# Gating half of the first layer's expert inputs on ScalarE, and spreading the second layer's gates by DMA

## The chip, the cores and the metric

The kernel runs on the 8 cores of one Trainium2 chip. The batch of 16 sequences of 256 tokens is split over the cores: each core takes 2 sequences and computes everything for them, and the cores exchange nothing. The metric is the device time in microseconds of the slowest core.

## The reference, cut to what matters

The input `x` has 16 x 256 tokens of width 128. Six blocks follow one another, each adding to `x` from a layer norm of it:

```python
x = x + 0.5 * L0_ffn(layernorm(x));  x = x + L0_attn(layernorm(x));  x = x + 0.5 * L0_ffn(layernorm(x))
x = x + 0.5 * L1_ffn(layernorm(x));  x = x + L1_attn(layernorm(x));  x = x + 0.5 * L1_ffn(layernorm(x))

# L0_ffn: 8 experts of 512, top 2, and a shared one
out = sum(mlp(flat, w_fc[e], w_proj[e]) * combine[:, e]) + mlp(flat, shared)   # mlp = relu(x W)^2 V
# L1_ffn: 64 experts of 64, top 8, and a shared one
h = silu(einsum('td,edf->etf', xf, W_up));  y = einsum('etf,efd->etd', h, W_down)
out = silu(xf @ Ws_up) @ Ws_down + einsum('etd,te->td', y, cw)    # cw: 8 normalised sigmoids a token
```

Both attentions have 16 heads and a causal window of 64. All is fp32 for the caller.

## The kernel before, in words

Every engine's instructions are written out by hand in the order in which it runs them, with semaphores between engines; there is no planner. `PHASES` is F0, A0, F0, F1, A1, F1 (numbered 0 to 5). Each phase runs over two items, one item being one sequence of 256 tokens (two tiles of 128).

**Precision.** A product is made of three TensorE passes (`three`, L1259 to L1261): both factors are split into a rounded part ("hi") and the rest ("lo"), and hi*hi, hi*lo and lo*hi are added. So every weight piece and every activation needs a hi (a rounding copy) and a lo (a subtraction). Weights come in 768 column pieces into a ring of 4 stages (L523); the hi is made by GpSimd (L572) or ScalarE (L777), the lo by VectorE (L917). A new piece is loaded when the lo of the piece four before it is done.

**An F0 item** has 18 units of 512 hidden values (two chunks of 128 by 256 tokens). For each: TensorE makes the up product (6 matmuls), ScalarE the relu (L728) and the square (L736), GpSimd the hi of the result (L606), VectorE its lo (L1085), and 5 units later (`LAG`) TensorE the down product (6 matmuls). Experts are gated on their input: since relu squared is homogeneous, `xn` is multiplied by the square root of the gate (`gated_x`, GpSimd, L593), for experts 2q and 2q+1 of pair q, two tiles each, so 16 instructions an item. TensorE transposes the result (`turn_xe`, L1305), ScalarE takes the hi (L718) and VectorE the lo (L1078).

**An F1 item** has 17 units: unit 0 is the shared expert, unit c of 1 to 16 holds experts 4c-4 to 4c-1. Here the gate multiplies the hidden values: ScalarE makes the silu (L728) into `r_f`; TensorE spreads the gates of a unit's experts over the partitions with two bf16 matmuls into a bank of PSUM (`cb`, L1465), of gates in three bf16 parts (`parts`, L1060 to L1068, transposed by `turn_cw` at the start of the item, copied by ScalarE at L707); VectorE multiplies bank and `r_f` (`mult_of`, L1133); ScalarE makes the hi (L744); the lo is made by VectorE (L1085) or, for the units 6, 7, 9, 10, 11, 13, 14, 15 (`POOL_LO`), by GpSimd (L609). Rings: `r_f` and `h_f` hold 4 units, hi and lo 6.

**Routing** of an item is made while the item before it runs: layer norm (L942), transpose (L1266), logits (L1287), then steps of `gate0` (17) or `gate1` (14) on VectorE, put by `GATE_DVE` at units 11 to 15 of that item (17 to 21 of an attention item). `turn_cw` waits for the last step of `gate1`.

Each engine's `ffn_item` or `f0_item`, `f1_item` walks through the units in order; VectorE at unit c makes the weight pieces' lo of that step, the routing steps (`prepare`), then its work of units c and c-1.

Of the kernel before, what the change touches and what calls it, by code (L numbers as in the profile page):

```python
# [51 lines left out]
PIECE = 768  # L52
CPP = PIECE // 256
# [78 lines left out]
class Attention:  # L132
# [71 lines left out]
TURN_XE = {0: 0, 3: 1, 6: 2, 10: 3}  # L204

# [18 lines left out]
def route_kind(ph, nxt):  # L224
    return (PHASES[ph], PHASES[nxt[0]]) if is_ffn(nxt) else None

# [23 lines left out]
def build(nc, x_in, w0_in, router_in, wqkv_in, wout_in, w1_in, bias1_in, const_in, sel_in,  # L250
          wa1_in, bqk1_in, wo1_in, brow1_in, out):
    with ExitStack() as ctx:
# [40 lines left out]
        ident, mask, iota8 = consts[:, 0:P], consts[:, P:P + 320], consts[:, P + 320:P + 320 + E0]  # L293
# [35 lines left out]
        e_m, e_w, e_cw, e_r1, e_r2 = e_rep, e_sig, e_b, e_a, e_sig  # L329
# [9 lines left out]
        xelo = place("xelo", [P, 2, 2, N], F32R, r)  # L339
        hhi = place("hhi", [P, RING, 2 * N], F32R, region_d())  # L340
# [5 lines left out]
        cwt = place("cwt", [96, 2, 2, N], BF16, region_e())  # L346
# [23 lines left out]
        pt1 = place("pt1", [P, 4, 384], F32, ra)  # L370
        MASKEDS, PTS, PROBS = {"A0": masked0, "A1": masked1}, {"A0": pt0, "A1": pt1}, {"A0": probs0, "A1": probs1}
# [15 lines left out]
        def gate_bank(ph, it, c):  # L387

            return GATES[cb_done.at(ph, it, c - 1) % 3]
# [28 lines left out]
        gate_dve = Signal(sem("gate_dve"), F0=17, F1=14)  # L418
# [4 lines left out]
        cwt_ready = Signal(sem("cwt_ready"), F1=1)  # L423

# [7 lines left out]
        xe_ready = Signal(sem("xe_ready"), F0=E0)  # L432
# [3 lines left out]
        cb_done = Signal(sem("cb_done"), F1=NU1 - 1)  # L436
# [61 lines left out]
        P0 = add_pieces(w0_in, flat(w0hi), flat(w0lo), NC0 * 256, lambda n: (0, 0, -1 if n < STAGES else CPP * n // 2 - 4))  # L498
# [5 lines left out]
        BY_ACT = [i for i in range(*P1) if (i - P1[0]) % 2 == 0]  # L504

        def hi_split(i):

            if i in BY_ACT:
                return w_hi_by_act, BY_ACT.index(i) + 1
            return w_hi, i + 1 - sum(k < i for k in BY_ACT)  # L510

        block = ctx.enter_context(nc.Block())

        @block.sync
        def _(sp):
            xv = x_in.rearrange("b (u p) d -> p (b u) d", p=P)
            ov = out.rearrange("b (u p) d -> p (b u) d", p=P)
            def piece_in(i):
                dram, _, _, n = pieces[i]
                if i >= STAGES:  # L520

                    sp.wait_ge(w_lo, i - STAGES + 1)
                sp.dma_start(stage[:, i % STAGES, 0:n], dram).then_inc(dma_stage[i % STAGES], 16)  # L523


            sp.dma_start(x[:, 0:BT, :], xv[:, 0:BT, :]).then_inc(dma_x[0], 16)
            sp.dma_start(consts[:], const_in).then_inc(dma_ident, 16)
            piece_in(0)
            sp.dma_start(router[:], router_in).then_inc(dma_router, 16)
            for i in range(1, STAGES):  # L530
                piece_in(i)
            sp.dma_start(x[:, BT:TILES, :], xv[:, BT:TILES, :]).then_inc(dma_x[1], 16)
            for i in range(STAGES, P0[1]):
                piece_in(i)
            sp.dma_start(wout[:], wout_in.rearrange("(c p) d -> p c d", p=P)).then_inc(dma_const, 16)
            sp.dma_start(ident_b[:], sel_in[:, 2048:2176]).then_inc(dma_const, 16)
            sp.dma_start(e_bias[:], bias1_in.rearrange("(a e) -> a e", a=1).broadcast_to([P, E1])).then_inc(dma_const, 16)
            sp.dma_start(sel[:], sel_in[0:96, 0:2048].rearrange("p (c k) -> p c k", c=16)).then_inc(dma_const, 16)
            for i in range(P0[1], len(pieces)):
# [6 lines left out]
            sp.dma_start(brow1[:], brow1_in).then_inc(dma_a1, 16)  # L546
            for b in range(BATCHES):

                sp.wait_ge(x_added.sem, x_added.at(LAST, b, 1))
                sp.dma_start(ov[:, BT * b:BT * b + BT, :], x[:, BT * b:BT * b + BT, :]).then_inc(dma_out, 16)  # L550
            sp.wait_ge(dma_out, 16 * BATCHES)

        @block.gpsimd
        def _(pool):
# [56 lines left out]
            def ffn_item(ph, it):  # L611
                nxt = following(ph, it)
                for c in range(UNITS[PHASES[ph]]):
                    pieces_hi(ph, it, c)
                    if PHASES[ph] == "F0":
                        if c == 0 and it == 0:
                            gated_x(ph, it, 0, 0)
                            gated_x(ph, it, 0, 1)
                        if c in (0, 1, 2, 3, 6, 7):

                            gated_x(ph, it, (c + 6) // 4 if c > 1 else 1, c % 2)
                        if NU0 - 3 <= c < NU0 - 1 and it == 0:
                            gated_x(ph, 1, 0, c - (NU0 - 3))
# [57 lines left out]
        def _(act):  # L681
# [22 lines left out]
            def cwt_of(ph, it):  # L704

                act.wait_ge(cw_turned.sem, cw_turned.at(ph, it, 1))
                nc.scalar.activation(cwt[:, it, :, :].rearrange("p h n -> p (h n)"),  # L707
                                     bank[MISC][0:96, 0:N].bitcast(BF16), ACT.Copy).then_inc(cwt_ready.sem, 1)

# [59 lines left out]
            def pieces_hi(ph, it, step):  # L769

                for i in piece_at.get((ph, it, step), ()):
                    if i in BY_ACT:
                        _, hi, _, n = pieces[i]
                        act.wait_ge(dma_stage[i % STAGES], 16 * (i // STAGES + 1))

                        act.wait_ge(y_done.sem, y_done.at(2, 0, 0))
                        nc.scalar.activation(hi, stage[:, i % STAGES, 0:n], ACT.Copy).then_inc(w_hi_by_act, 1)  # L777

            def f0_item(ph, it):
                for c in range(NU0):  # L780
# [115 lines left out]
            xt_hi_of(0, 0, MISC)  # L896
            gate_act_of(0, 0)
# [10 lines left out]
        def _(dve):  # L908
            def pieces_lo(ph, it, step):

                for i in piece_at.get((ph, it, step - (2 if PHASES[ph] == "F1" else 0)), ()):
                    piece_lo(i)
# [105 lines left out]
            def gate1(ph, it, k):  # L1018
# [4 lines left out]
                elif k == 5:  # L1023
                    dve.wait_ge(gate_sig.sem, gate_sig.at(ph, it, 1))
                elif k == 10:

                    if cw_turned.past(ph, it, 0):
                        dve.wait_ge(cw_turned.sem, cw_turned.at(ph, it, 0))
                if step.past(ph, it, k - 1):
# [92 lines left out]
            def mult_of(ph, it, c):  # L1122
# [105 lines left out]
            xn_of(0, 0)  # L1228
            dve.wait_ge(dma_ident, 16)
# [7 lines left out]
            xt_lo_of(0, 0, MISC)  # L1237

# [17 lines left out]
        def _(pe):  # L1256
# [34 lines left out]
            def turn_xe(ph, it, q):  # L1291
                pe.wait_ge(xe_ready.sem, xe_ready.at(ph, it, 2 * q + 2))
# [94 lines left out]
            def tail(ph, it):  # L1387
# [81 lines left out]
            def f1_item(ph, it):  # L1469
# [4 lines left out]
                for c in range(NU1):  # L1474
                    if is_ffn(prv) or c >= len(A_UPS[PHASES[prv[0]]]):
                        up_of_tokens(ph, it, c)
                    if c >= 2:
                        cb(ph, it, c - 1)
                    elif c == 0 and is_ffn(prv) and PHASES[prv[0]] == "F1":
                        cb(*prv, NU1 - 1)  # L1480
# [25 lines left out]
            def job_bank(ph, a, it, name, i):  # L1506
# [7 lines left out]
                elif PHASES[ph - 1] == "F1":  # L1514

                    c = max(c for c in range(1, NU1) if gate_bank(ph - 1, 1, c) == b)
# [240 lines left out]
```

## Time and profile before

| | |
|---|---|
| time, median of 3 runs | 424.91 us (424.51 to 426.05) |
| the profiled execution | 424.17 us, its span 422.2 us (slowest of 8 cores, 417.9 to 422.2) |
| TensorE, VectorE, ScalarE, GpSimd busy | 362.4, 298.8, 284.0, 235.9 us |
| mean TensorE clock granted | 0.963 to 0.980 of full |
| moved by DMA | 13.80 MB |

The span runs from the first to the last instruction of the core; the 2 us between it and the time lie around it. PE is TensorE's matmuls, PEld its weight loads, DVE VectorE, ACT ScalarE, POOL GpSimd, SP the queue that issues DMAs. In this execution the first F0 phase takes the span's 10 to 86 us, the first attention 86 to 157, the second F0 phase 157 to 228, the first F1 phase 228 to 297, the second attention up to 353, the last F1 phase to the end.

### The profile page before, as it was taken

How to read it: one execution, taken by the hardware profiler on the slowest of the kernel's cores; microseconds unless marked ns; L12 is line 12 of the kernel's file. 1: busy time of each engine (PE TensorE's matmuls, PEld its weight loads, DVE VectorE, ACT ScalarE, POOL GpSimd, SP SyncE). 2: the span in 40 equal slices, each digit the busy share in tenths (PEclk: the TensorE clock that was granted, in tenths of full speed). 3: DMA queues.
4: the chain of work that ended last, by engine and by line, in shares of the span. 5: the costliest groups of instructions: out<-in, count | busy, mean ns of one | idle time of the engine just before them, and what ended most of it. 6: DMA issues, size and time to landing. Idle time of an engine off the chain costs nothing.

```text
span 422.2 us, 8610 instructions; the slowest of 8 cores (417.9 to 422.2 us)
## 1 busy us (share of the span) xinstructions
PE 362.4 (86%) x2868; PEld 318.9 (76%) x2868; DVE 298.8 (71%) x882; ACT 284.0 (67%) x671; POOL 235.9 (56%) x351
## 2 busy tenths in 40 slices
PE   1386879999999978896997998999989989898996
PEld 1286868997776757795997987989756657797995
DVE  3678967947646573897699688674768876868753
ACT  1366567758878455883888666766778967676773
POOL 3899799924434346969873064235557751134053
PEclk9999999999999999997898999899969999999999
DMA  7626402100000000222110100000000000000000
GB/s 190 149 87 187 131 2 74 47 31 2 2 2 4 0 2 3 74 77 68 45 57 1 28 1 2 2 0 2 2 2 0 3 2 2 1 2 0 14 2 13
DMA packets 7853, 13.80 MB, mean 33 GB/s; under 512 B 1313, under 2 KB 4130, under 8 KB 7810
## 3 DMA queue, kind: packets, MB, share of 16 engines
q1 hardware_dynamic: 7810, 13.26, 11.4%
q8 instruction: 23, 0.38, 0.3%
q14 instruction: 20, 0.16, 0.1%
HBM read 12.99 MB, written 0.26 MB: 31 GB/s over the span
## 4 chain that ended last, share of the span: by engine, by line
PE 42%; POOL 20%; DVE 19%; issue 12%; ACT 4%; DMA 1%; SPq 0%; DVEq 0%; POOLq 0%; ACTq 0%
PE bank L1259 9%; PE bank L1260 8%; PE bank L1261 8%; POOL xe L593 7%; POOL hhi L606 7%; PE bank L1594 4%; DVE hlo L1085 3%; DVE h_f L1133 3%; PE bank L1617 3%; PE bank L1465 2%; POOL w0hi L572 2%; PE bank L1583 2%; DVE xn L942 2%; PE bank L1560 2%; DVE masked L1162 2%
## 5 line engine op out<-in xcount | busy, mean ns | idle before, releaser
L728 ACT ACTIVATE r_f<-bank 128x512 f32<-128x512 f32 (+1 forms) x140 | 82.2, 587 | 29.6 <-PE bank L1261 28.0
L1085 DVE TENSOR_TENSOR hlo<-h_f,hhi 128x512 fp32r<-128x512 f32 (+1 forms) x108 | 84.3, 794 | 13.0 <-POOL hhi L606 10.9
L666 POOL TENSOR_SCALAR probs<-probs,rsums 128x128 f32<-128x128 f32 (+1 forms) x128 | 51.1, 412 | 44.1 <-DVE rsums L1176 43.8
L609 POOL TENSOR_TENSOR hlo<-h_f,hhi 128x512 fp32r<-128x512 f32 x32 | 42.1, 1320 | 50.4 <-ACT hhi L744 50.4
L1133 DVE TENSOR_TENSOR h_f<-bank,r_f 128x512 f32<-128x512 f32 x64 | 43.9, 689 | 34.8 <-PE bank L1465 31.8
L826 ACT ACTIVATE probs<-masked,negmax 128x128 f32<-128x128 f32 (+1 forms) x128 | 53.5, 421 | 19.1 <-DVE negmax L1162 18.6
L744 ACT ACTIVATE hhi<-h_f 128x512 fp32r<-128x512 f32 (+1 forms) x68 | 42.0, 618 | 34.8 <-DVE h_f L1133 33.9
L606 POOL TENSOR_SCALAR hhi<-h_f 128x512 fp32r<-128x512 f32 x72 | 54.4, 762 | 14.6 <-ACT h_f L736 14.4
L1162 DVE CUSTOM_DVE_ANT_0 masked<-bank,consts 128x128 f32<-128x128 f32 (+1 forms) x128 | 36.0, 319 | 34.6 <-PE bank L1585 34.1
L736 ACT ACTIVATE h_f<-r_f 128x512 f32<-128x512 f32 x72 | 45.4, 632 | 5.5 <-DVE hlo L1085 3.9
L593 POOL TENSOR_SCALAR xe<-xn,gate 128x128 f32<-128x128 f32 x64 | 45.1, 715 | 2.1 <-DVE gate L1015 2.1
L1259 PE MATMUL bank<-xehi,w0hi 128*128 128x256 f32 x128 | 38.8, 303 | 7.8 <-DVE xelo L1078 5.3
L1259 PE MATMUL bank<-hhi,w0hi 128*128 128x256 f32 x144 | 43.0, 299 | 0.6 <-ACT acc_sb L693 0.6
L1259 PE MATMUL bank<-hhi,w1hi 128*128 128x256 f32 x132 | 42.1, 319 | 0.8 <-ACT acc_sb L693 0.8
L1260 PE MATMUL bank<-hlo,w0hi 128*128 128x256 f32 x144 | 41.2, 286 | 0.0
L1259 PE MATMUL bank<-xthi,w1hi 128*128 128x256 f32 x132 | 39.3, 298 | 2.1 <-DVE w1lo L917 2.1
L1261 PE MATMUL bank<-hhi,w0lo 128*128 128x256 f32 x144 | 41.1, 286 | 0.0
L1260 PE MATMUL bank<-xtlo,w1hi 128*128 128x256 f32 x132 | 38.0, 288 | 0.0
L1261 PE MATMUL bank<-xthi,w1lo 128*128 128x256 f32 x132 | 37.8, 286 | 0.0
L577 POOL TENSOR_TENSOR rstd<-var,nhalf 128x2 f32<-128x2 f32 x12 | 9.5, 792 | 50.5 <-DVE var L937 50.5
L1260 PE MATMUL bank<-hlo,w1hi 128*128 128x256 f32 x132 | 36.8, 279 | 0.0
L1261 PE MATMUL bank<-hhi,w1lo 128*128 128x256 f32 x132 | 36.8, 279 | 0.0
(162 smaller groups left out, 1072.2 us busy)
## 6 DMA issues: line engine op xcount, KB each, us to landing
stage<-in_w SPq DMA_DIRECT2D x23, 384.0 KB, 3.2
stage<-in_wqkv SPq DMA_DIRECT2D x4, 384.0 KB, 3.7
wout<-in_wout SPq DMA_DIRECT2D x1, 512.0 KB, 5.1
sel<-in_sel SPq DMA_DIRECT2D x1, 384.0 KB, 6.3
stage<-in_wa SPq DMA_DIRECT2D x1, 384.0 KB, 3.2
x<-in_x SPq DMA_DIRECT2D x2, 128.0 KB, 5.0
wo<-in_wo SPq DMA_DIRECT2D x1, 256.0 KB
out<-x SPq DMA_DIRECT2D x2, 128.0 KB, 2.2
```

What stands on the lines that cost most here:

```text
L593: ins = nc.gpsimd.tensor_scalar(xe[:, q % 2, e, j, :], xn[:, it, j, :], gate[:, it, j, 2 * q + e:2 * q + e + 1], 1.0, ALU.mult, ALU.mult)
L606: nc.gpsimd.tensor_scalar(hi, h, 1.0, 1.0, ALU.mult, ALU.mult).then_inc(hi_made.by(g), 1)
L666: ins = nc.gpsimd.tensor_scalar(p, p, rsums[:, u % PR, t:t + 1], 1.0, ALU.mult, ALU.mult)
L728: nc.scalar.activation(r_f[:, g % RR, 0:n], bank[g % UPB][:, 0:n], func).then_inc(act_made.by(g), 1)
L736: nc.scalar.activation(h_f[:, g % HR, :], r_f[:, g % RR, :], ACT.Square).then_inc(h_made.by(g), 1)
L826: ins = nc.scalar.activation(dst, src, ACT.Exp, bias=negmax[:, u % PR, t:t + 1], scale=-1.0, accum_out=sums[:, u % PR, t:t + 1])
L1085: nc.vector.tensor_tensor(hlo[:, g % RING, 0:n], h_f[:, g % HR, 0:n], hhi[:, g % RING, 0:n].bitcast(F32), ALU.subtract).then_inc(lo_made.b ...
L1133: ins = nc.vector.tensor_tensor(h, bank[gate_bank(ph, it, c)][:], r, ALU.mult)
L1162: ins = nc.vector.tensor_tensor_reduce(out=MASKEDS[a.kind][:, u % MASKED_BUFS, cols], in0=bank[u % 2][:, cols], in1=mask[:, cols], scale=- ...
L1259: nc.tensor.matmul(o, whi, vhi, start=start, stop=False)
L1260: nc.tensor.matmul(o, whi, vlo, start=False, stop=False)
L1261: return nc.tensor.matmul(o, wlo, vhi, start=False, stop=stop)
```

## The change

In F0, `gated_x` is split: GpSimd gates `xn` for expert 2q of a pair (8 instructions an item) and ScalarE for expert 2q+1 (8 `activation` Identity instructions with the gate as scale). The order by unit is in `GATED_X`. `turn_xe` waits for both.

The hi of the first layer's weight pieces 0, 2, 5, 8 and 11 moves from GpSimd to ScalarE (`BY_ACT`); hi's of pieces 4 to 11 come one unit earlier, and VectorE makes a piece's lo two units after its hi in every phase (in F0 it was the same unit). At the very start the constants are cut in two DMAs, the router is loaded ahead of the weights, and the lo of the transposed tokens is made ahead of the router's split.

In F1, TensorE spreads the gates of units 1 to 6 only. For units 7 to 16 (`SPREAD_UNITS`) the fp32 gates are reordered by VectorE (step 15 of `gate1`, two copies), transposed by two more matmuls in `turn_cw`, copied by ScalarE to `cw_rows` (64 x 256), written to DRAM by the SP queue, and read back by one broadcasting DMA a unit: 4 rows of 256 tokens to 128 partitions, even partitions two of them, odd ones the other two, 256 KB in SBUF, in a ring of 7 buffers. A buffer is filled again when `h_f` of 7 spread units before has been made into a hi. VectorE's product of these units reads the buffer in SBUF instead of the bank in PSUM. The F1 weights are reordered on the host to fit. `step 15` lies at unit 15 (14, 20) of the item before.

```diff
+BY_PE = 6
+SPREAD_BUFS = 7
+SPREAD_UNITS = range(BY_PE + 1, NU1)
+GATED_X = ((0, 0), (1, 1), (3, 2), (7, 3))
...
-        P0 = add_pieces(w0_in, ..., lambda n: (0, 0, -1 if n < STAGES else CPP * n // 2 - 4))
+        P0 = add_pieces(w0_in, ..., lambda n: (0, 0, -1 if n < STAGES else CPP * n // 2 - 5))
-        BY_ACT = [i for i in range(*P1) if (i - P1[0]) % 2 == 0]
+        BY_ACT = [0, 2, 5, 8, 11] + [i for i in range(*P1) if (i - P1[0]) % 2 == 0]
...
             # sync
+            def rows_out(ph, it):
+                n = rows_ready.at(ph, it, 0)
+                sp.wait_ge(rows_ready.sem, n + 1)
+                sp.dma_start(rows_dram[n].rearrange("u s a t -> (u s a) t"), cw_rows[:]).then_inc(dma_rows, 16)
+                sp.wait_ge(dma_rows, 16 * (n + 1))
+            def spread_in(ph, it, units):
+                for c in units:
+                    n = spread_unit(ph, it, c)
+                    if n >= SPREAD_BUFS:
+                        sp.wait_ge(*h_made.at(unit_of_spread(n - SPREAD_BUFS)))
+                    src = rows_dram[rows_ready.at(ph, it, 0), c - 1].rearrange("s a t -> s (a t)").unsqueeze(0)
+                    sp.dma_start(spreads[n % SPREAD_BUFS][:], src.broadcast_to([64, 2, 2 * N])).then_inc(
+                        dma_spread[n % SPREAD_BUFS], 16)
...
             # scalar
             def cwt_of(ph, it):
                 act.wait_ge(cw_turned.sem, cw_turned.at(ph, it, 1))
+                nc.scalar.activation(cw_rows[:], bank[MISC][0:E1, N:2 * N], ACT.Copy).then_inc(rows_ready.sem, 1)
                 nc.scalar.activation(cwt[...], bank[MISC][0:96, 0:N].bitcast(BF16), ACT.Copy).then_inc(cwt_ready.sem, 1)
+            def gated_x(ph, it, q):
+                act.wait_ge(gate_dve.sem, gate_dve.at(ph, it, gate_dve.per["F0"]))
+                if xe_turned.past(ph, it, q - 1):
+                    act.wait_ge(xe_turned.sem, xe_turned.at(ph, it, q - 1))
+                for j in range(BT):
+                    ins = nc.scalar.activation(xe[:, q % 2, 1, j, :], xn[:, it, j, :], ACT.Identity,
+                                               scale=gate[:, it, j, 2 * q + 1:2 * q + 2])
+                ins.then_inc(xe_by_act.sem, 1)
...
             # vector
-                for i in piece_at.get((ph, it, step - (2 if PHASES[ph] == "F1" else 0)), ()):
+                for i in piece_at.get((ph, it, step - 2 if step >= 2 else -2), ()):
...
+                elif k == 15:
+                    for j in range(BT):
+                        ins = nc.vector.tensor_copy(e_mixed[:, j, :].rearrange("p (u s a) -> p u a s", s=2, a=2),
+                                                    e_cw[:, j, :].rearrange("p (u a s) -> p u a s", a=2, s=2))
...
+                elif c in SPREAD_UNITS:
+                    m = spread_unit(ph, it, c)
+                    dve.wait_ge(dma_spread[m % SPREAD_BUFS], 16 * (m // SPREAD_BUFS + 1))
+                    ins = nc.vector.tensor_tensor(h, spreads[m % SPREAD_BUFS][:], r, ALU.mult)
...
             # tensor
-                    if c >= 2:
+                    if 2 <= c <= BY_PE + 1:
                         cb(ph, it, c - 1)
```

## Rows read from the trace of the kernel before

**Rows 1.** The page: busy time of the span, the chain that ended last, DMA issues.

```profile
PE 362.4 (86%) x2868; PEld 318.9 (76%) x2868; DVE 298.8 (71%) x882; ACT 284.0 (67%) x671; POOL 235.9 (56%) x351
...
PE 42%; POOL 20%; DVE 19%; issue 12%; ACT 4%; DMA 1%; SPq 0%; DVEq 0%; POOLq 0%; ACTq 0%
...
stage<-in_w SPq DMA_DIRECT2D x23, 384.0 KB, 3.2
```

**Rows 2.** Stretches: length; PE, PEld, DVE, ACT, POOL busy; granted clock; DMA share; GB/s.

```profile
16.00:55.00 39.00, 27.57 (x202) 26.00 (x202) 31.38 (x59) 21.51 (x39) 35.44 (x42) 1.00 0.47 128
55.00:86.00 31.00, 27.49 (x223) 26.26 (x224) 23.81 (x34) 22.78 (x41) 30.13 (x40) 1.00 0.17 51
157.00:192.00 35.00, 29.22 (x240) 27.62 (x236) 25.54 (x59) 25.77 (x46) 26.47 (x38) 1.00 0.15 46
192.00:229.00 37.00, 31.52 (x237) 30.68 (x237) 30.01 (x54) 27.70 (x48) 29.20 (x40) 0.91 0.16 49
...
368.00:389.00 21.00, 18.29 (x156) 17.20 (x154) 15.82 (x36) 14.28 (x26) 9.71 (x8) 1.00 0.00 1
...
399.00:417.00 18.00, 18.00 (x155) 17.37 (x154) 10.10 (x15) 11.82 (x20) 10.38 (x8) 1.00 0.00 1
```

**Rows 3.** Groups of 16 to 86 us: count, busy us, mean ns, idle before.

```profile
L606 POOL TENSOR_SCALAR hhi<-h_f 128x512 fp32r<-128x512 f32 x34 | 26.2, 779 | 0.4 <-ACT h_f L736 0.4
L593 POOL TENSOR_SCALAR xe<-xn,gate 128x128 f32<-128x128 f32 x32 | 23.1, 733 | 1.1 <-DVE gate L1015 1.1
...
L572 POOL TENSOR_SCALAR w0hi<-stage 128x768 fp32r<-128x768 f32 x8 | 10.1, 1257 | 0.0
```

**Rows 4.** Single lines over the whole span: duration in ns, least, median, most.

```profile
L593 POOL TENSOR_SCALAR xe<-xn,gate x64: 362/372/1790, 16.1 to 213.0; 128x128 f32<-128x128 f32 x64
...
L606 POOL TENSOR_SCALAR hhi<-h_f x72: 610/618/1322, 19.6 to 228.1; 128x512 fp32r<-128x512 f32 x72
...
L917 DVE TENSOR_TENSOR w0lo<-stage,w0hi x12: 944/952/1358, 9.1 to 47.8; 128x768 fp32r<-128x768 f32 x12
```

**Rows 5.** Timeline (start us, us): VectorE and GpSimd meeting in F1.

```profile
400.15 1.30 POOL L609 TENSOR_TENSOR hlo<-h_f,hhi 128x512 fp32r<-128x512 f32 x1 [10.60 <-ACT hhi L744]
400.35 0.69 DVE L1133 TENSOR_TENSOR h_f<-bank,r_f 128x512 f32<-128x512 f32 x1 [0.34 <-PE bank L1465]
...
414.85 1.30 POOL L609 TENSOR_TENSOR hlo<-h_f,hhi 128x512 fp32r<-128x512 f32 x1 [0.34 <-ACT hhi L744]
415.73 0.98 DVE L1085 TENSOR_TENSOR hlo<-h_f,hhi 128x512 fp32r<-128x512 f32 x1 [0.70 <-ACT hhi L744]
```

**Rows 6.** Timeline of VectorE and TensorE where F1 begins.

```profile
227.10 1.36 DVE L917 TENSOR_TENSOR w1lo<-stage,w1hi 128x768 fp32r<-128x768 f32 x1
228.51 0.38 PE L1259 MATMUL bank<-xthi,w1hi 128*128 128x256 f32 x1 [2.12 <-DVE w1lo L917]
...
229.52 2.49 DVE L1085 TENSOR_TENSOR hlo<-h_f,hhi 128x512 fp32r<-128x512 f32 x4
```

**Rows 7.** Timeline of TensorE around the spreading matmuls of the last item.

```profile
409.62 0.39 PE L1465 MATMUL bank<-cwt,sel 96*128 96x256 bf16 x2
409.77 0.36 PE L1259 MATMUL bank<-hhi,w1hi 128*128 128x256 f32 x1
409.97 0.28 PE L1260 MATMUL bank<-hlo,w1hi 128*128 128x256 f32 x1
...
411.25 0.39 PE L1465 MATMUL bank<-cwt,sel 96*128 96x256 bf16 x2
```

**Rows 8.** Timeline of TensorE: the gates' transpose before the last item.

```profile
385.71 0.42 PE L1314 MATMUL bank<-ident_b,parts 128*96 128x128 bf16 x4 [1.35 <-DVE parts L1068]
```

**Rows 9.** Timeline of the start: first transpose of gated tokens.

```profile
18.96 1.12 PE L1305 MATMUL bank<-consts,xe 128*128 128x128 f32 x4 [4.80 <-POOL xe L593]
```

**Rows 10.** ScalarE on small tiles, whole span, least, median, most ns.

```profile
L702 ACT ACTIVATE e_sig<-e_a x4: 309/310/312, 221.2 to 377.7; 128x128 f32<-128x128 f32 x4
...
L826 ACT ACTIVATE probs<-masked,negmax x128: 386/424/463, 96.5 to 347.4; 128x128 f32<-128x128 f32 x64, 128x192 f32<-128x192 f32 x64
```

More of the change, by code:

```diff
@@ L225, in route_kind, with gated_at @@
     return (PHASES[ph], PHASES[nxt[0]]) if is_ffn(nxt) else None
+def gated_at(it, c):
+    jobs = [(it, q) for when, q in GATED_X if when == c and (q or it == 0)]
+    return jobs + ([(1, 0)] if it == 0 and c == NU0 - 3 else [])
 def late(u, lag, ph, it):
@@ L250, in build @@
 def build(nc, x_in, w0_in, router_in, wqkv_in, wout_in, w1_in, bias1_in, const_in, sel_in,
-          wa1_in, bqk1_in, wo1_in, brow1_in, out):
+          wa1_in, bqk1_in, wo1_in, brow1_in, rows_dram, out):
     with ExitStack() as ctx:
@@ L339, in build @@
         xelo = place("xelo", [P, 2, 2, N], F32R, r)
+        r = region_c()
+        r["byte"] += RR * 2 * N * 4
+        spreads = [place(f"spread{i}", [P, 2 * N], F32, r) for i in range(4)]
         hhi = place("hhi", [P, RING, 2 * N], F32R, region_d())
@@ L345, in build @@
         pt0 = place("pt0", [P, 4, 384], F32, region_d())
-        cwt = place("cwt", [96, 2, 2, N], BF16, region_e())
+        r = region_e()
+        cwt = place("cwt", [96, 2, 2, N], BF16, r)
+        cw_rows = place("cw_rows", [E1, N], F32, r)
         rb = region_b()
@@ L370, in build @@
         pt1 = place("pt1", [P, 4, 384], F32, ra)
+        spreads += [place(f"spread{i}", [P, 2 * N], F32, ra) for i in range(4, SPREAD_BUFS)]
         MASKEDS, PTS, PROBS = {"A0": masked0, "A1": masked1}, {"A0": pt0, "A1": pt1}, {"A0": probs0, "A1": probs1}
@@ L387, in gate_bank, with spread_unit @@
         def gate_bank(ph, it, c):
-            return GATES[cb_done.at(ph, it, c - 1) % 3]
+            return GATES[(BY_PE * it + c - 1 + (2 if ph == LAST else 0)) % 3]
+        def spread_unit(ph, it, c):
+            return (sum(kind == "F1" for kind in PHASES[:ph]) * BATCHES + it) * len(SPREAD_UNITS) + c - SPREAD_UNITS[0]
         dma_ident = sem("dma_ident")
@@ L423, in build @@
         cwt_ready = Signal(sem("cwt_ready"), F1=1)
+        rows_ready = Signal(sem("rows_ready"), F1=1)
+        dma_rows = sem("dma_rows")
+        dma_spread = [sem(f"dma_spread{i}") for i in range(SPREAD_BUFS)]
         up_done = Signal(sem("up_done"), **UNITS)
@@ L510, in hi_split, with unit_of_spread @@
             return w_hi, i + 1 - sum(k < i for k in BY_ACT)
+        def unit_of_spread(n):
+            i, c = divmod(n, len(SPREAD_UNITS))
+            ph = [q for q, kind in enumerate(PHASES) if kind == "F1"][i // BATCHES]
+            return slot(ph, i % BATCHES, SPREAD_UNITS[c])
         block = ctx.enter_context(nc.Block())
@@ L526, in _ @@
             sp.dma_start(x[:, 0:BT, :], xv[:, 0:BT, :]).then_inc(dma_x[0], 16)
-            sp.dma_start(consts[:], const_in).then_inc(dma_ident, 16)
-            piece_in(0)
+            sp.dma_start(consts[:, 0:P + E0], const_in[:, 0:P + E0]).then_inc(dma_ident, 16)
             sp.dma_start(router[:], router_in).then_inc(dma_router, 16)
-            for i in range(1, STAGES):
+            for i in range(STAGES):
                 piece_in(i)
             sp.dma_start(x[:, BT:TILES, :], xv[:, BT:TILES, :]).then_inc(dma_x[1], 16)
+            sp.dma_start(consts[:, P + E0:P + E0 + 320], const_in[:, P + E0:P + E0 + 320]).then_inc(dma_const, 16)
             for i in range(STAGES, P0[1]):
@@ L546, in _ @@
             sp.dma_start(brow1[:], brow1_in).then_inc(dma_a1, 16)
+            spread_in(3, 0, SPREAD_UNITS[4:])
+            for ph, it in ((3, 1), (5, 0), (5, 1)):
+                rows_out(ph, it)
+                spread_in(ph, it, SPREAD_UNITS)
             for b in range(BATCHES):
@@ L615, in ffn_item @@
                     if PHASES[ph] == "F0":
[L616 to L623, printed above, removed]
+                        for item, q in gated_at(it, c):
+                            gated_x(ph, item, q)
                     if c == 6 and (ph, it) == (3, 0):
@@ L786, in f0_item @@
                     square_of(ph, it, c)
+                    if (ph, it, c) == (0, 0, 0):
+                        gated_x(ph, it, 0)
                     if (ph, it, c) == (0, 0, 1):
                         xe_hi_of(ph, it, 0)
+                    for item, q in gated_at(it, c):
+                        if (ph, item, q) != (0, 0, 0) and (item, q) != (0, 0):
+                            gated_x(ph, item, q)
                     prepare(ph, it, c)
@@ L896, in _ @@
             xt_hi_of(0, 0, MISC)
+            pieces_hi(0, 0, -1)
             gate_act_of(0, 0)
@@ L1310, in turn_cw @@
                 pe.wait_ge(gate_dve.sem, gate_dve.at(ph, it, gate_dve.per["F1"]))
+                for j in range(BT):
+                    nc.tensor.transpose(bank[MISC][0:E1, N + j * P:N + (j + 1) * P],
+                                        e_mixed[:, j, :], ident)
                 turned = bank[MISC][0:96, 0:N].bitcast(BF16)
@@ L1514, in job_bank @@
                 elif PHASES[ph - 1] == "F1":
-                    c = max(c for c in range(1, NU1) if gate_bank(ph - 1, 1, c) == b)
+                    c = max(c for c in range(1, BY_PE + 1) if gate_bank(ph - 1, 1, c) == b)
                     pe.wait_ge(*h_made.at(slot(ph - 1, 1, c)))
@@ L1694 @@
     proj1 = np.concatenate([f32("L1_ffn_Ws_down"), pad.T, down1.reshape(E1 * FF1, D)], axis=0).T
-    w1 = chunks(np.ascontiguousarray(fc1), np.ascontiguousarray(proj1))
+    order = np.arange((1 + E1 // 2) * P).reshape(-1, 2, FF1)
+    order = np.concatenate([order[0].reshape(-1), order[1:].transpose(0, 2, 1).reshape(-1)])
+    w1 = chunks(np.ascontiguousarray(fc1[order]), np.ascontiguousarray(proj1[:, order]))
     wq, bq = f32("L1_attn_Wq").reshape(D, KV1, 4, 1, DH1), f32("L1_attn_bq").reshape(KV1, 4, 1, DH1)
@@ L1730 @@
         for part in range(3):
-            sel[part * 32 + 2 * j, j, 0:64] = 1
-            sel[part * 32 + 2 * j + 1, j, 64:128] = 1
+            sel[part * 32 + 2 * j, j, 0::2] = 1
+            sel[part * 32 + 2 * j + 1, j, 1::2] = 1
     sel[:, 16, :] = np.eye(P)
@@ L1746 @@
            for n, a in arrays.items()]
+    rows_dram = nc.dram_tensor("rows", (4, 16, 2, 2, N), F32, kind="Internal").ap()
     out = nc.dram_tensor("out_0", arrays["x"].shape, F32, kind="ExternalOutput").ap()
-    build(nc, *aps, out)
+    build(nc, *aps, rows_dram, out)
     x = f32("L0_attn_x")
```

52 lines of the change are left out of this document (28 added, 24 removed), and 6 rows, old and new, of the table GATE_DVE.

## The prediction

> **What bounds the kernel now.** I read the page first: TensorE is busy 86% of the span, yet it makes up only 42% of the chain that ended last; GpSimd and VectorE, busy less, make up 39% [rows 1]. So the bound changes with the stage, and the stretches come next. In the F0 phases GpSimd is busy 35.4 of 39 us, 30.1 of 31, 26.5 of 35 and 29.2 of 37 [rows 2], while TensorE has slack: 27.6 of 39 in the first of them. In the last F1 item TensorE is busy all 18 of 18 us, VectorE 10.1, GpSimd 10.4 [rows 2].
>
> Is GpSimd slow, or held up? The groups of 16 to 86 us give the gating a mean of 733 ns and the hi copy 779 ns [rows 3]; over the span the least and median of the two are 362 and 372, 610 and 618 [rows 4]. Half of GpSimd's time in F0 is waiting inside an instruction. For whom, the timeline of F1 shows: VectorE's lo of the last unit, two inputs in SBUF, is issued at 415.73 while GpSimd's lo runs from 414.85 to 416.15, and ends at 416.71, 0.56 us after GpSimd's end: it had not run before. VectorE's gate product, one input in PSUM, starts at 400.35 inside another GpSimd lo; it takes its usual 0.69 and the lo its usual 1.30 [rows 5]. So VectorE with two SBUF inputs and GpSimd exclude each other; VectorE with a PSUM input does not. I call the excluded time a hold.
>
> Holds of 16 to 86 us: 34 hi copies by 0.61 = 20.7; 32 gatings by 0.36 = 11.5; 12 piece hi's (the row's 8 and 4 of the attention weights; 768 wide against 512, so some 0.85) = 10.2; 32 lo's by 0.62 (2.49 for four) = 19.8; 14 piece lo's by 0.95 = 13.3 [rows 3, 4, 6]. That is 75 us of rows in 70 us (a row starts a little ahead of its hold). F0 is bound by this exclusion.
>
> **The change, part by part.**
>
> *F0 gating and piece hi's.* Per phase 16 gatings leave GpSimd: 16 x 0.36 = 5.8 us of holds. In the first phase the hi's of pieces 5, 8, 11 leave too, 3 x 0.85 = 2.5. So 8.3 and 5.8 us of holds go. ScalarE's gating has a pointer scale on 128 columns: below, the sigmoid without pointer on as many, 0.31; above, the exp with pointer bias, 0.39 [rows 10]. I take 0.36, nearer the upper one as both have the pointer: 16 x 0.36 = 5.8 us a phase (5.0 to 6.2), and 2.5 for pieces. ScalarE is then busy 44.3 + 8.3 = 52.6 of about 62 us in the first phase and 53.5 + 5.8 = 59 of about 67 in the second [rows 2]; TensorE 55 and 61 in the same times. With two more engines at 85 to 90%, not all holds come back as time: I take 80% of 8.3 = 6.7 and 75% of 5.8 = 4.3.
>
> *Start.* The first transpose of gated tokens starts at 18.96, after 4.8 us of waiting for gating [rows 9]: four gatings, the first held 1.79 us [rows 4]. Now two on GpSimd lie beside two on ScalarE (2 x 0.36 less), and the router no longer lands behind 384 KB of weights, so logits come some 0.6 earlier. Together 1.3 us. F0 and start: -12.3 us.
>
> *Later piece lo's.* The last F1 piece's lo moves from unit 15 to 17 on VectorE. Today TensorE waits 2.12 us for exactly this one at the start of F1 (228.51) [rows 6]. Two lo's by 0.62 and the last gate steps go ahead of it, and gate step 15 too: some 1.9 later, of which 0.5 is had back where TensorE then waited for the gates' parts. +1.4.
>
> *Spreading in F1, what it saves.* One `cb` takes TensorE 409.62 to 409.77, and the step after it is 0.20 instead of 0.116 ((411.25 - 409.97) / 11): 0.23 us a unit, period 1.63 [rows 7]. 40 units lose it: 9.3 us, if TensorE stays the bound.
>
> *What it costs.* VectorE's product of units 7 to 16 now has two SBUF inputs: a hold of 0.60 (as a lo) where 0.69 stood beside everything. Those are the units where GpSimd makes 7 of the 10 lo's at 1.30. From the product of unit 7 to the end of the last item: 10 products x 0.60, lo's of units 6 to 16: 8 on GpSimd x 1.30, 3 on VectorE x 0.62: 6.0 + 10.4 + 1.9 = 18.3 us of holds. Unit 7's product can start 0.34 sooner than at 400.35, as it no longer waits for `cb`, and the end was 416.71, 16.7 later [rows 5]. So the last item ends 1.6 later, TensorE's gain unused. Item by item (holds in the stretch of units 7 to 16, by the same count):
> - 368 to 389: VectorE's steps up to the gates' parts decide, since TensorE waits for them at 385.71 [rows 8]. 5.4 of product holds, less what VectorE idled for `cb` (a fair part of its 5.2 idle us [rows 2]), and step 15 (two small copies, 0.3 to 0.6): +1.3.
> - 244 to 266: the same, plus two attention pieces with hi and lo: +2.
> - 278 to 297: no gates of a next item, so TensorE is the bound today; it gains 2.3 and then meets the holds: -0.5.
> - 399 to 417: +1.6.
> - Starting each item: the copy to `cw_rows`, ahead of the gates' copy on ScalarE (0.3 to 0.4), and two transposes: +0.2 x 4 = +0.8.
>
> *DMA.* 256 KB a unit; a piece of 384 KB lands in 3.2 us [rows 1], and 16 to 55 us moved 128 GB/s at a DMA share of 0.47, so 128 to 272 GB/s when asked: 1 to 2 us each, against a unit of 1.4 to 1.6. Rows are ready some 1 us after an item's start, at most 3.2 to DRAM and 3.2 back: the first buffer is there by 7.4, and unit 7 needs it at 7 x 1.63 = 11.4 [rows 2, 7]. Hidden by units 0 to 6; I take nothing. Without that cover, each us late is a us of VectorE. SP has nothing queued behind them but the next rows and, in phase 3, four small attention loads needed later.
>
> Sum: -12.3 + 1.4 + 1.3 + 2 - 0.5 + 1.6 + 0.8 = -5.7, from the profiled 424.17 to 418.5; the median lies 0.7 above the profiled execution, so 419.2, which I give as 419.
>
> The Trainium skill, "SBUF — State Buffer", section "SBUF: two separate sides", says that VectorE and GpSimd share one pair of ports as an exclusive lock held for a whole instruction, taken by a VectorE operation with two SBUF inputs against any GpSimd operation that reads SBUF. By that rule, the trace agrees: 0.98 us against a hold of 0.56. Without the rule the F1 part would be -9.3 instead of about +5.
>
> **Rivals.**
> - *A. F1 gains too.* If VectorE's products slip in front of GpSimd's lo's (they are ready as soon as the silu is, not after `cb`), and GpSimd runs late within the 4 unit ring and 5 unit lag, TensorE's 9.3 shows by two thirds in three items. For: the lo's hold 12.3 of the last item's 16.7 us and leave 4.4. Against: the products need 6.0. The four items give -6.2 instead of +4.4: 408.6.
> - *B. Slower.* Place: units 7 to 16 of F1. If a product always queues behind the lo of the unit before, the chain product, hi (on ScalarE, taken as GpSimd's 0.62 for the size), GpSimd lo runs in series: 0.6 + 0.62 + 1.3 = 2.5 us a unit instead of 1.63. Seven units an item, four items: 28 x 0.87 = +24, with -12.3 + 2.2 of the rest: about 439. It decides from 10.1 / 28 = 0.36 us a unit on. Against: r_f of the next unit is ready before, and VectorE issues the next product while the hi is being made.
> - *C. ScalarE takes F0's gain.* It has the relu and square of each unit in order, and gating waits behind or ahead of them. If ScalarE (53 and 59 us busy) becomes the bound with its waits of 10 to 15% unmoved, F0 gives 5 and F1 still costs 6.6: 426.
> - *D. The spreads come late.* 64 partitions read the same 2 KB; no row shows such a transfer. At 3 us each, above my bound, the tenth is there at 7.4 + 27 = 34, where unit 16 wants it at 11.4 + 9 x 1.63 = 26: 8 us an item, over 440. I count it on B's side.
>
> **Chances and range.** Forecast 0.50, A 0.20, B and D 0.13, C 0.17. The forecast's own range is 414 to 423; with A and C the range is 406 to 428, leaving about 0.18 out. What a measurement can tell from no change is 0.5%, 2.1 us. Faster by more: A, most of the forecast, a little of C: 0.68. Within: 0.16. Slower: B, D and part of C: 0.16.
>
> **What would show it.** In the profile after: GpSimd's gating has 32 instructions with half the busy time and F0 phases end about 8 and 4 to 5 us shorter; the hi copy's mean falls toward 0.65. VectorE's product splits into 24 of 0.69 and 40 with a mean over 1 us where they meet GpSimd; GpSimd's lo keeps a mean above 1.3. The last item's units 7 to 16 have a period of 1.6 to 1.9, with TensorE waiting for VectorE's or GpSimd's lo, not busy 18 of 18. VectorE never waits for a spread's DMA. Wrong it would be if the product's mean stayed at 0.6 and the period fell to 1.41 (A), if it rose over 2.1 (B), if VectorE waited for DMA (D), or if ScalarE were busy over 95% in F0 (C).

## The result

The changed kernel takes 420.0 us (median of 3 runs, 419.01 to 420.05) against 424.9; the ratio is 0.988, with an interval of 0.985 to 0.991. A fourth execution, in which the cores of one die ran at a granted clock of 0.83 to 0.90, took 441.2 us; executions of that kind are left out of every median and comparison here. The forecast was 419, with 406 to 428 around it. The profiled execution of the changed kernel took 419.01 us, its span 417.2.

The page of the changed kernel (its slowest core, core 0): busy times, the chain that ended last, two kinds of DMA. They answer [rows 1].

```profile
PE 356.7 (85%) x2796; PEld 314.9 (75%) x2796; DVE 314.5 (75%) x890; ACT 294.6 (71%) x712; POOL 215.4 (52%) x314
...
PE 42%; DVE 23%; issue 14%; POOL 10%; ACT 7%; DMA 3%; SPq 1%; POOLq 0%; DVEq 0%; ACTq 0%
...
spread<-rows SPq DMA_DIRECT2D x40, 256.0 KB, 3.8
...
rows<-cw_rows SPq DMA_DIRECT2D x4, 64.0 KB, 1.9
```

GpSimd's share of the chain has halved, from 20 to 10%. VectorE has grown: 15.7 us more busy, with 8 more instructions. Some 10 us of it lie in the 40 products from the spread buffer: the page gives them 37.9 us, a mean of 967 ns, where 40 at the 0.69 of before would be 27.6. The marks in the table are the starts of the first relu or silu of each item; each number is the median over the 8 cores of the profiled execution.

| us | before | changed | difference |
|---|---|---|---|
| start, to the first relu | 11.7 | 11.1 | -0.6 |
| first F0 phase and first attention | 143.6 | 137.0 | -6.6 |
| second F0 phase, items 0 and 1 | 36.3 + 36.9 | 37.7 + 37.4 | +2.0 |
| first F1 phase, item 0 | 36.5 | 38.8 | +2.3 |
| its item 1 and the second attention | 87.1 | 85.5 | -1.6 |
| last F1 phase, item 0 | 35.5 | 35.9 | +0.4 |
| its item 1, to the end | 33.5 | 33.0 | -0.5 |

The whole gain lies in the first F0 phase: from the start of the relu of its last unit to the start of the second F0 phase, which is mostly the attention, it is 68.9 us in both kernels. The second F0 phase is 2.0 longer, and F1 costs 0.6 in all. All rows from here on, unless said otherwise, are of core 7, as those of before were.

Single lines of the changed kernel over the span (least, median, most ns): GpSimd's half of the gating, ScalarE's half, VectorE's product from the spread buffer, GpSimd's lo. The first answers [rows 4].

```profile
L644 POOL TENSOR_SCALAR xe<-xn,gate x32: 364/368/1788, 15.3 to 203.3; 128x128 f32<-128x128 f32 x32
...
L766 ACT ACTIVATE xe<-xn,gate x32: 385/390/405, 15.2 to 203.8; 128x128 f32<-128x128 f32 x32
...
L1206 DVE TENSOR_TENSOR h_f<-spread,r_f x40: 674/685/1787, 241.0 to 408.8; 128x512 f32<-128x512 f32 x40
...
L660 POOL TENSOR_TENSOR hlo<-h_f,hhi x32: 1260/1319/1752, 239.7 to 410.0; 128x512 fp32r<-128x512 f32 x32
```

The product takes 0.68 when nobody is in the way, as the one from PSUM did (0.69), but up to 1.79. What happens then stands in the timeline of its last item (start us, us), where groups of like instructions are merged; it answers [rows 5].

```profile
400.14 5.81 DVE L1206 TENSOR_TENSOR h_f<-spread,r_f 128x512 f32<-128x512 f32 x4
400.36 5.04 POOL L660 TENSOR_TENSOR hlo<-h_f,hhi 128x512 fp32r<-128x512 f32 x3 [1.29 <-ACT hhi L804]
...
408.28 3.40 POOL L660 TENSOR_TENSOR hlo<-h_f,hhi 128x512 fp32r<-128x512 f32 x2
408.79 1.76 DVE L1206 TENSOR_TENSOR h_f<-spread,r_f 128x512 f32<-128x512 f32 x1
...
411.25 0.99 DVE L1157 TENSOR_TENSOR hlo<-h_f,hhi 128x512 fp32r<-128x512 f32 x1 [0.70 <-ACT hhi L804]
```

Four products in 5.81 us beside three of GpSimd's lo's in 5.04: from 400.80 on each row lasts about as long as product and lo together, so one engine works while the other waits, in turns. Three lo's fill 5.04 us, 1.68 each where one alone takes 1.3, so a turn of both is 1.7 us. TensorE, whose own work is some 1.4 a unit (1.63 less the 0.23 of the spreading), is no longer the bound. Stretches (columns as in [rows 2]) show the same:

```profile
16.00:52.00 36.00, 29.23 (x212) 27.11 (x213) 30.07 (x60) 26.26 (x51) 27.60 (x34) 1.00 0.53 138
...
186.00:224.00 38.00, 29.94 (x234) 29.28 (x233) 33.13 (x62) 30.12 (x56) 23.16 (x30) 0.92 0.16 48
394.00:412.00 18.00, 16.56 (x136) 16.05 (x135) 16.95 (x15) 12.09 (x22) 13.35 (x8) 1.00 0.29 87
```

In 394 to 412 VectorE is busy 16.95 of 18 with 15 instructions, where before it was 10.10 with 15 [rows 2]. In the first F0 item GpSimd is down to 27.6 of 36, from 35.4 of 39; in the second phase's item 1 it is down to 23.2 of 38, and still that item is no shorter.

### The profile page after: what moved, and what is told of

Read it like the earlier page. It is cut to its first block, busy times and chain, and to the rows that moved or that the text cites. A ratio compares the mean times of both kernels' runs of the same rounds, so it can differ in the third digit from the quotient of the medians.

```text
span 417.2 us, 8541 instructions; the slowest of 8 cores (413.1 to 417.2 us)
## 1 busy us (share of the span) xinstructions
PE 356.7 (85%) x2796; PEld 314.9 (75%) x2796; DVE 314.5 (75%) x890; ACT 294.6 (71%) x712; POOL 215.4 (52%) x314
## 4 chain that ended last, share of the span: by engine, by line
PE 42%; DVE 23%; issue 14%; POOL 10%; ACT 7%; DMA 3%; SPq 1%; POOLq 0%; DVEq 0%; ACTq 0%
PE bank L1334 9%; PE bank L1336 8%; PE bank L1335 8%; DVE hlo L1157 5%; PE bank L1669 4%; POOL hhi L657 4%; DVE h_f L1206 3%; DMA stage<-in_w 3%; PE bank L1692 3%; POOL xe L644 2%; PE bank L1658 2%; PE bank L1635 2%; ACT r_f L788 2%; DVE masked L1238 2%; DVE h_f L1209 2%
## 5 line engine op out<-in xcount | busy, mean ns | idle before, releaser
L657 POOL TENSOR_SCALAR hhi<-h_f 128x512 fp32r<-128x512 f32 x72 | 60.1, 837 | 28.2 <-ACT h_f L796 27.1
L660 POOL TENSOR_TENSOR hlo<-h_f,hhi 128x512 fp32r<-128x512 f32 x32 | 46.3, 1456 | 45.1 <-ACT hhi L804 44.9
L1206 DVE TENSOR_TENSOR h_f<-spread,r_f 128x512 f32<-128x512 f32 x40 | 37.9, 967 | 5.9 <-ACT r_f L788 5.6
L1334 PE MATMUL bank<-hhi,w1hi 128*128 128x256 f32 x132 | 39.7, 301 | 2.6 <-POOL hlo L660 1.4
L628 POOL TENSOR_TENSOR rstd<-var,nhalf 128x2 f32<-128x2 f32 x12 | 10.5, 878 | 54.2 <-DVE var L1006 53.9
L1335 PE MATMUL bank<-xelo,w0hi 128*128 128x256 f32 x128 | 36.8, 288 | 0.0
```

The source lines that it names most:

```text
L657: nc.gpsimd.tensor_scalar(hi, h, 1.0, 1.0, ALU.mult, ALU.mult).then_inc(hi_made.by(g), 1)
L660: nc.gpsimd.tensor_tensor(lo, h, hi.bitcast(F32), ALU.subtract).then_inc(lo_made.by(g), 1)
L1206: ins = nc.vector.tensor_tensor(h, spreads[m % SPREAD_BUFS][:], r, ALU.mult)
L1334: nc.tensor.matmul(o, whi, vhi, start=start, stop=False)
L1335: nc.tensor.matmul(o, whi, vlo, start=False, stop=False)
```

## The experiments

**The parts, each alone.** Here is the first: the start's order, the gating on ScalarE, the moved hi's and lo's, and TensorE spreading all gates as before.

> The start's new order, the gating on ScalarE and the moved piece hi's and lo's, with TensorE still spreading all 16 units' gates. Theory (F0 and F1 parts add): the whole gain of the change comes from here, as the trace after shows the first F0 phase some 7 us shorter, the second some 1 longer; 418.5 to 420.5 us against 424.9. Rival (the first part gives little, F1's saving carries the change): 423 or more.

It took 418.25 us; ratio 0.9845, 0.983 to 0.986. This is 0.25 us under the theory's range: this part alone is 1.75 us faster than the whole change, and the whole gain comes from it.

The second part is the spreading by DMA alone.

> The spreading by DMA for units 7 to 16 alone, on the kernel before. Theory (VectorE's product and GpSimd's lo exclude each other and eat TensorE's saving): within 1 us of before, 424 to 426. Rival A (TensorE's 9.3 us show by two thirds): 418 to 420. Rival B (exclusion costs more than is saved): over 427.

It took 426.9; ratio 1.0037, 1.002 to 1.005. By the ratio that is 1.6 us slower than before, by the medians 2.0. It lies between the theory's 426 and rival B's 427, and its sign is rival B's: what the spreading by DMA costs is somewhat more than what it saves. The two parts add: 0.9845 x 1.0037 = 0.988, the ratio of the change.

**Saving and exclusion, each alone.** The spreading costs TensorE time and gives VectorE a PSUM operand. Two kernels on the base of the one before take these apart.

```diff
 # hold_only: spreading kept, product from SBUF
-ins = nc.vector.tensor_tensor(h, bank[gate_bank(ph, it, c)][:], r, ALU.mult)
+other = stage[:, 1, 0:2 * N] if c > 6 else bank[gate_bank(ph, it, c)][:]
+ins = nc.vector.tensor_tensor(h, other, r, ALU.mult)
...
 # no_spread_psum: no spreading for units 7 to 16, product from PSUM
-if c >= 2:
+if 2 <= c <= 7:
     cb(ph, it, c - 1)
... (the last unit's cb is gone too, and the banks are numbered anew)
-dve.wait_ge(cb_done.sem, cb_done.at(ph, it, c))
+if c <= 6:
+    dve.wait_ge(cb_done.sem, cb_done.at(ph, it, c))
```

> The kernel before, with all spreading matmuls kept and waited for, but VectorE's product of units 7 to 16 reads a tile of old weights in SBUF in place of the bank, so those units' gates are left out. It has the exclusion and not the saving. Theory: per item the chain of holds of units 7 to 16 starts 1.4 us later than with the DMA, so +1.5 to +3 us an item: 430 to 436. Rival (no exclusion between a product with two SBUF inputs and GpSimd's lo): 424.5, or less by the 0.09 us that each product is shorter.

It took 430.0; ratio 1.0117, 1.010 to 1.013, the low end of the theory's range: +5.0 us for 40 products whose second operand lies in SBUF. The products of this kernel:

```profile
L1134 DVE TENSOR_TENSOR h_f<-stage,r_f x40: 676/724/1827, 243.8 to 416.8; 128x512 f32<-128x512 f32 x40
L1134 DVE TENSOR_TENSOR h_f<-bank,r_f x24: 683/692/693, 232.4 to 400.7; 128x512 f32<-128x512 f32 x24
```

One line, one engine, one shape: the 24 with the bank spread over 10 ns, the 40 without it over 1150 ns. The Trainium skill's page "SBUF — State Buffer", section "SBUF: two separate sides" with its part "Who interferes with whom", names the same split: a VectorE operation with two inputs in SBUF and a GpSimd operation that reads SBUF shut each other out, and one with at most one input in SBUF, outside VectorE's faster 2-port modes, does not contend with GpSimd. By that rule the trace agrees: 10 ns of spread with the bank, 1150 without.

> The kernel before, with no spreading matmuls for units 7 to 16; VectorE's product still reads a bank of PSUM (with older gates in it, so those units' gates are left out). It has TensorE's saving and not the exclusion. Theory: units 7 to 16 fall from a period of 1.63 to 1.41 where nothing else binds, 9.3 us less at most and 5 at least since the gate steps bind in two items: 416 to 420. Rival (F1 was bound by VectorE's and ScalarE's chain anyway): 423 to 425.

It took 420.3; ratio 0.989, 0.9875 to 0.991: -4.5 us, where 5 at least was expected. In its stretch of the last item TensorE is again busy 18 of 18:

```profile
393.00:411.00 18.00, 18.00 (x152) 17.81 (x151) 11.04 (x17) 12.61 (x22) 10.31 (x8) 1.00 0.03 8
```

So in the time of the slowest core the saving is worth 4.5 of TensorE's 9.3 us, and the exclusion by itself costs 5.0. (Between the marks of the F1 items, over the median core of the profiled executions, it is -6.4 and +6.3.) Their sum is +0.5; the DMA version has +1.6. The rest, about 1 us, is no larger than the intervals. It may be what both leave out: step 15, two more transposes and `cw_rows`; these were not timed by themselves.

**ScalarE's new wait.** In both F0 phases ScalarE stood still in front of its gating for the next item, in the changed kernel's second one like this (start us, us):

```profile
180.40 0.64 ACT L796 ACTIVATE h_f<-r_f 128x512 f32<-128x512 f32 x1
183.34 0.69 ACT L766 ACTIVATE xe<-xn,gate 128x128 f32<-128x128 f32 x2 [2.31 <-DVE gate L1084]
183.94 0.57 ACT L788 ACTIVATE r_f<-bank 128x512 f32<-128x512 f32 x1
```

The relu of unit 16 is queued behind a wait for the next item's gates. My prediction had not listed this wait. Was it what the second F0 phase lost?

```diff
-if (ph, item, q) != (0, 0, 0) and (item, q) != (0, 0):
+if (ph, item, q) != (0, 0, 0) and item == it and q:
     gated_x(ph, item, q)
+if it == 0 and c == NU0 - 1:
+    gated_x(ph, 1, 0)
```

> The changed kernel, with ScalarE's gating of the second item's first pair moved from unit 15 of the first item, ahead of unit 16's relu, to unit 17, behind its square; GpSimd's half stays. Theory (the trace after shows ScalarE waiting 2 to 3 us there for the gates in each F0 phase, with the relu of unit 16 queued behind it, and TensorE then 3 us short of work): 2 to 4 us less in all, 416 to 418. Rival (the hold chain of GpSimd and VectorE is the bound there and ScalarE's wait lies beside it): within 0.7 us of 420.0.

It took 420.5; ratio 0.990, 0.987 to 0.992. My theory fell, the rival held. The second phase's item 0 became 1.1 shorter and item 1 0.7 longer; the first phase, with its attention, 0.4 longer. In the second phase the wait is gone from ScalarE's list, yet its price is not in the time.

**The later lo's.**

```diff
-for i in piece_at.get((ph, it, step - 2 if step >= 2 else -2), ()):
+for i in piece_at.get((ph, it, step if ph == 2 else step - 2 if step >= 2 else -2), ()):
```

> The changed kernel, with VectorE's lo of the F1 weight pieces in the second F0 phase back in the unit of the hi. Theory (TensorE waits 4.5 us at the start of F1 for the last of them, 2.1 before): 1.5 to 2.5 us less, 417.5 to 418.5. Rival (the wait moves to the gates' parts, which the earlier lo delays): within 0.7 us of 420.0.

It took 417.8; ratio 0.984, 0.981 to 0.986: 2.2 us off, as the theory said. TensorE's waits from 180 to 230 us (total, times, longest), first of the changed kernel, then of this one:

```profile
PE bank L1334 <- DVE w1lo L986: 4.5, 1, 4.5
PE bank L1334 <- DVE xelo L1150: 3.1, 1, 3.1
```

```profile
PE bank L1334 <- DVE w1lo L986: 2.1, 1, 2.1
...
PE bank L1334 <- DVE xelo L1150: 1.8, 1, 1.8
...
PE bank L1388 <- DVE e_rep L1139: 0.9, 1, 0.9
```

The first wait is back at the 2.1 of before [rows 6]. The second F0 phase fell from 75.2 to 71.5 us, 3.7 less and 1.7 under before; 1.2 of it came back later, by the marks in item 1 of the first F1 phase and the second attention (87.0 against 85.5 us). What took it there is not settled. The new wait of 0.9 us, for step 15, did not make item 0 of F1 longer (38.9 against 38.8).

TensorE's granted clock followed the first wait. In the changed kernel TensorE was busy 1.23 of the 5 us from 217 to 222, and its clock was 0.50 of full, 1.2 of 2.4 GHz, for 6.8 us from 221.5 on; before it was busy 3.40 of the 5 us from 223 to 228, and the clock was 0.50 for 3.4 us from 230.0. With the lo's back it was again 3.4 us, from 220.5. The other cores are split: in the changed kernel six of eight have 6.8 us there, before one, with the lo's back two. A matmul step is 0.21 us in such a stretch and 0.12 after it, so 3.4 us more of it cost up to 1.7 us. The forecast had no term for this.

**Gating and piece hi's apart.** `BY_ACT` without 0, 2, 5, 8, 11:

> The changed kernel with the hi's of the first layer's weight pieces 0, 2, 5, 8, 11 back on GpSimd; the gating stays split. Theory (a hold of 0.85 us each comes back, three of them in the bound stretch, and two at the start): 1.5 to 3 us more than 420.0, 421.5 to 423. Rival (ScalarE's gating alone made the gain of the first F0 phase): within 0.7 us of 420.0.

It took 421.6; ratio 0.992, 0.990 to 0.995: +1.6, in the theory's range at its low end. Between the marks 1.2 of it lie in the start and the first F0 phase. So of the 7.2 us won there some 1.2 are the pieces'. The other 6 came with ScalarE's gating, the hi's a unit earlier, the lo's two units later and the new start together; no run takes these apart.

**Moving GpSimd's lo's away from the products.**

```diff
-POOL_LO = (6, 7, 9, 10, 11, 13, 14, 15)
+POOL_LO = (1, 2, 3, 4, 5, 7, 10, 13)
```

> The changed kernel, with GpSimd's eight lo's put at units 1, 2, 3, 4, 5, 7, 10, 13, five of them where VectorE's product still reads PSUM. Theory (exclusion in units 7 to 16 is what F1's saving is lost to): holds of units 7 to 16 fall from some 17.5 to 13.5 us an item, TensorE's 1.41 us a unit binds where no gate steps do, 3 to 6 us less in all: 414 to 417. Rival (VectorE's own load of product and lo, 1.2 us a unit and the gate steps, binds instead): 419 to 423.

It took 411.9; ratio 0.970, 0.967 to 0.972: 8.1 us under the changed kernel, more than the 3 to 6 expected. Its last item, in the stretch of 18 us that answers 394 to 412 above:

```profile
386.00:404.00 18.00, 18.00 (x152) 17.78 (x151) 13.48 (x20) 12.47 (x22) 5.48 (x5) 1.00 0.30 88
```

TensorE is busy 18 of 18 again, and VectorE has room though it now makes more lo's. Within such a stretch of this kernel the groups are (count, busy, mean ns):

```profile
L1206 DVE TENSOR_TENSOR h_f<-spread,r_f 128x512 f32<-128x512 f32 x10 | 8.2, 825 | 2.1 <-ACT r_f L788 2.0
...
L660 POOL TENSOR_TENSOR hlo<-h_f,hhi 128x512 fp32r<-128x512 f32 x5 | 6.7, 1335 | 8.3 <-ACT hhi L804 8.3
```

and in the changed kernel, 394 to 412:

```profile
L1206 DVE TENSOR_TENSOR h_f<-spread,r_f 128x512 f32<-128x512 f32 x10 | 13.9, 1428 | 0.0
...
L660 POOL TENSOR_TENSOR hlo<-h_f,hhi 128x512 fp32r<-128x512 f32 x8 | 13.3, 1692 | 13.7 <-ACT hhi L804 13.7
```

Was it the exclusion, or were the old units bad in themselves? The same edit on the gating part alone:

> The gating part alone (TensorE spreads all gates, product reads PSUM) with GpSimd's lo's moved to the same units 1, 2, 3, 4, 5, 7, 10, 13. Theory (the 8 us that the move gave the changed kernel are TensorE's saving, set free from the exclusion): nothing to gain here, 416.5 to 419.5 against 418.25. Rival (the old units of GpSimd were bad in themselves, as VectorE's gate steps met them): 412 to 415.

It took 416.0; ratio 0.980, 0.977 to 0.983: 2.3 less than 418.25, so the theory's "nothing to gain" was too little and the rival's 412 to 415 too much. The move is worth 2.3 where the product reads PSUM and 8.1 where it reads SBUF. Read the other way, spreading by DMA costs 1.75 us with the old units and saves 4.0 with the new ones (416.0 to 411.9). These 5.8 us, well clear of the intervals, appear only where both edits meet, and the rows above show the exclusion shrinking there: the product's mean falls from 1428 to 825 ns, the lo's from 1692 to 1335. But where TensorE still spreads all gates it is also the bound, so a part of the difference may be that nothing could be won there. A kernel with the moved lo's, no spreading matmuls and the product from PSUM would tell; it was not run.

**Together.** The moved lo's and the earlier piece lo's on the changed kernel:

> The changed kernel with both single edits that won: GpSimd's lo's at units 1, 2, 3, 4, 5, 7, 10, 13, and the F1 pieces' lo in the unit of their hi. They touch different phases, so they should add: 411.9 - 2.1, 409 to 411 us, faster than the kernel before, the changed one and the gating part alone. Rival (what the second F0 phase wins is lost at F1's entry): 411.5 or more.

It took 410.1; ratio 0.966, 0.964 to 0.968. It is faster than every other kernel here, 3.4% under the one before and 2.4% under the change. For a base without the DMA spreading, with the late gate and the early lo:

> The gating part alone (no spreading by DMA), with ScalarE's gating of the second item's first pair at unit 17 and the F1 pieces' lo in the unit of their hi. Theory (both losses add and neither is F1's): 3 to 5 us under the 418.25 of the gating part alone: 413 to 415.5. Rival: within 0.7 us of it.

It took 417.0, ratio 0.981, 0.978 to 0.984: 1.2 under the gating part alone, where 3 to 5 were expected and the rival had at most 0.7. The second F0 phase is 3.4 shorter there (75.0 to 71.6) and the first phase 0.5 longer. Much of it reached the median core and not the slowest, which sets the time: over all cores of the runs the median span went from 415.1 to 412.4 us, 2.7 less. With intervals 0.6% wide, why the slowest core kept so little stays open.

## Why the prediction came out as it did

The total is right to 1 us, and that is luck. F0, the start and the later lo's were put at -10.9 and gave -5.2 between the marks; F1 was put at +5.2 and gave +0.6. Errors of 5.7 and 4.6 us in opposite directions cancelled. The mechanism is another matter: that VectorE with two SBUF inputs and GpSimd exclude each other, and that this eats TensorE's saving in F1, was forecast and is shown by `hold_only` and `no_spread_psum`, and borne out by the moved lo's.

- *First phase and start, -8.0.* Measured -7.2 (-0.6 to the first relu, -6.6 in the phase). The size is right: the first transpose of gated tokens starts at 17.47 instead of 18.96, 1.5 earlier where 1.3 was put. The cause is in part argued: the pieces' share was timed, 1.2 us where 2.5 us of holds were theirs, and the rest came with several edits at once. The sign given for it did not come. The hi copy's mean was to fall toward 0.65 us; it rose from 0.76 to 0.84 (pages), so the copies, which stayed on GpSimd, became longer and not shorter. And "half of GpSimd's time is waiting" was too much: by the forecast's own rows it is half for the gating (0.73 against 0.37) and a fifth for the hi copy (0.78 against 0.62), about a third in all.
- *Second phase, holds -4.3.* Mis-sized. With the piece lo's at their old unit the phase gains 1.7. The forecast took 75% of 5.8 us of holds; 30% came. What took the place is not settled: ScalarE's new wait was my theory, and removing it moved time between items without saving any.
- *Later piece lo's, +1.4.* Mis-sized. The step looked at the last piece alone; its wait grew from 2.12 to 4.5 us (+2.4 where +1.9 less 0.5 was put), with a longer stretch at half clock behind it. The schedule of all eleven costs 3.7 in the phase and 2.2 in the whole, by the run with that one edit.
- *F1, +5.2 with the item starts.* Mis-sized: measured +0.6 between the marks. The saving and the cost are both as described, shown by the two opposite kernels (-4.5 and +5.0), but the sum of holds used 1.30 and 0.60 as if they stood end to end. In turns, a pair took 1.7, not 1.9. In the last item the holds were put at 18.3 us. From the product of unit 7 at 395.52 to the end of the last lo at 412.24 it took 16.7. That is what 8 lo's with a product each at 1.70 together, two more products at 0.60 and three of VectorE's lo's at 0.62 add up to. So instead of 1.6 later, the item ends 0.5 sooner. Item 1 of the first F1 phase, with the attention behind it, forecast at -0.5, gave -1.6.
- *The gates' parts before item starts, +1.3 and +2.* The items gave +0.4 and +2.3.
- *ScalarE's gating 0.36.* 0.39 a row, two in 0.69, so 0.35 each: right.
- *DMA hidden.* Right in its effect: no wait of the trace is put down to a spread's DMA, and D never came. The size was low: 1 to 2 us each was put, and the median from issue to landing is 3.8, more than a unit's 1.7; the ring of 7 lets them start ahead.
- *Rival A.* Did not come with the units as they were. With GpSimd's lo's moved, the spreading saves 4.0 us, of the 6.2 that A had. *B*: the chain never ran in series; a turn is 1.7 us, not 2.5. *C*: ScalarE is busy 73 to 88% in F0's stretches, not 95.

Of the other signs, the product's mean over 40 is 0.97 (page), just under the 1 us named; GpSimd's lo rose to 1.46, the turn of 1.7 us lies in the 1.6 to 1.9 named, and the second F0 phase became longer, not 4 to 5 us shorter.

## What to carry to other kernels

Before an operand is moved from PSUM to SBUF to spare TensorE, count who else needs VectorE's second way into SBUF in the same units: here the same edit cost 1.75 us or saved 4.0, by where GpSimd's subtractions lay. When two engines exclude each other, add up their holds, not their busy times; take the length of a pair from a stretch in which they take turns, if there is one; and give each its own units. When a piece of work is moved by two units "where there is room", time that alone: here it cost 3.7 us in a phase in which the rest of the change gained 1.7. And add up the terms of a forecast that came true: two large errors can cancel, as here.

## What the runs showed of the hardware that I had not expected

The exclusion turns in pairs once both engines have work: from 400.80 to 405.95 product and lo alternate with 1.7 us a pair, some 0.28 less than the 0.68 + 1.30 of the two rows alone. So rows overlap a little at their ends; two of VectorE's in a run, 0.68 each, start 0.60 apart (399.54 and 400.14). How the rest divides between the two engines is not shown.

The spread's reads were not slow enough to matter: for each buffer, two pieces of 2 KB of DRAM are read by 64 partitions each, and 40 such transfers of 256 KB, up to seven under way by the ring, landed after a median of 3.8 us, beside 3.5 for the weight pieces of 384 KB (page of the changed kernel). No engine's wait is put down to one of them.
